# Two down products of the last early shared group interleaved with the first expert pairs, and two transfers queued further back

## What was changed

TensorE leaves the last two down products of group 3 out of the group and does one in step 0 and one in step 1 of the pairs, each behind the turns of the pair. VectorE's closing of that group (it waits for the sums, and adds them to `xy`) moves behind its split of pair 1. On the sync queue, the store of group 3 moves from ahead of all pair steps to step 1, behind the load of pair 3. The load of group 5's tokens moves from there to step 35, the last pair's turn.

```diff
@@ sync
             for half in range(2):
                 load_pair(half * 2 * P, half)
-            store_job(sp, BEFORE - 1)
-            load_tokens(sp, BEFORE + 1)
 
             def step(k, q, m):
                 if there(m, -2):
                     wait_for(sp, xb_turned, m + 1)
                     load_pair(m * 2 * P + 4 * P, q % 2)
+                if isinstance(m, int) and m == 1:
+                    store_job(sp, BEFORE - 1)
+                if isinstance(m, int) and m == PAIRS - 1:
+                    load_tokens(sp, BEFORE + 1)
                 if there(m, 3):
@@ vector
                 low(n, SH_CHUNKS - 1)
-
+                if n != BEFORE - 1:
+                    close(n, j)
+
+            def close(n, j):
                 xy_n = xy_of[jobs[j][3]]
                 loaded(dve, j)
...
                                       xbt_h[:, q, :, :], ALU.subtract).then_inc(xb_low, 1)
+                if isinstance(m, int) and m == 1:
+                    close(BEFORE - 1, BEFORE - 1)
                 if there(m, 1):
@@ tensor
                     if c >= 2:
                         down(n, c - 2)
-                down(n, SH_CHUNKS - 2)
-                down(n, SH_CHUNKS - 1)
+                if n != BEFORE - 1:
+                    down(n, SH_CHUNKS - 2)
+                    down(n, SH_CHUNKS - 1)
...
                     ins_.then_inc(xb_turned, 1)
+                if isinstance(m, int) and m < 2:
+                    down(BEFORE - 1, SH_CHUNKS - 2 + m)
                 if there(m, 1):
```

## What the kernel has to compute

```python
x = x + tanh(g_xattn[0]) * xattn(layernorm(x), ctx)
xf = layernorm(x).reshape(-1, 256)
probs = softmax(xf @ gate_w.T)
top_p, top_i = top_k(probs, 2)
combine = zeros((n, 8)).at[arange(n)[:, None], top_i].set(top_p)
h = silu(einsum('nc,efc->enf', xf, expert_fc1)) * einsum('nc,efc->enf', xf, expert_fc2)
y = einsum('ne,enc->nc', combine, einsum('enf,ecf->enc', h, expert_proj))
shared = silu(xf @ shared_fc1.T) * (xf @ shared_fc2.T) @ shared_proj.T
x = x + tanh(g_ffn[0]) * (y + sigmoid(xf @ shared_gate_w.T) * shared)
```

## Where the time went without the edit

| what | value |
|---|---|
| median of three runs | 1168.38 us |
| the profiled execution's own time | 1167.33 us |
| its span in the trace | 1165.6 us |
| PE busy | 1090.0 us (94%) |
| DVE, ACT, POOL busy | 827.3, 680.8, 683.3 us |
| mean granted TensorE clock | 0.975 of full speed |

### One profiled run, no edit

The page is one execution under the profiler, slowest core; times in us unless marked ns, Lnnn a source line. Parts: engine busy times, 40 slices in busy tenths (PEclk is TensorE's granted clock), DMA queues, the critical chain, the costliest instruction groups (busy, mean ns, idle before and its releaser), DMA issues. The chain is left out here.

```text
span 1165.6 us, 27434 instructions
## 1 busy us (share of the span) xinstructions
PE 1090.0 (94%) x8498; PEld 963.3 (83%) x8499; DVE 827.3 (71%) x1718; ACT 680.8 (58%) x2324; POOL 683.3 (59%) x881
## 2 busy tenths in 40 slices
PE   5899999999999999999999999848999799999997
PEld 3688888888888888888888888737877799998886
DVE  5878878887887887888788787647444556663666
ACT  5667775776776677677667767422244355553222
POOL 4677776777777677777767777532765000003773
PEclk9899999999999999999999999769999899999999
DMA  8111211121121112112111211154676444444664
GB/s 290 36 43 47 62 61 46 42 78 42 46 68 53 46 46 74 43 45 72 48 46 51 69 38 34 37 166 156 214 250 214 132 136 131 133 128 141 203 208 127
DMA packets 103152, 113.72 MB, mean 98 GB/s; under 512 B 10169, under 2 KB 90434, under 8 KB 102722
## 3 DMA queue, kind: packets, MB, share of 16 engines
q1 hardware_dynamic: 89666, 87.89, 24.1%
q0 software_dynamic: 6144, 16.79, 4.3%
q10 hardware_dynamic: 7296, 8.46, 2.4%
HBM read 62.76 MB, written 50.33 MB: 97 GB/s over the span
## 5 line engine op out<-in xcount | busy, mean ns | idle before, releaser
L399 ACT ACTIVATE sq_junk<-qk 128x128 bf16<-128x128 f32 x640 | 188.5, 298 | 58.3 <-DVE qk L541 58.0
L1204 POOL DMA_INDIRECT ex_all<-sorted_y,slot x64 | 66.3, 1036 | 185.7 <-DMA sorted_y<-raw_p 166.5
L343 POOL TENSOR_TENSOR rnorm<-meansq,neg_half 128x4 f32<-128x4 f32 x160 | 161.5, 1010 | 12.5
L62 PE MATMUL yb<-wo_h,ot_h 128*128 128x256 f32 x512 | 155.6, 304 | 12.6 <-DVE ot_l L648 12.6
L528 DVE TENSOR_TENSOR qt_l<-turn,qt_h 128x512 f16<-128x512 f32 x128 | 85.6, 689 | 89.1 <-ACT qt_h L489 89.1
L64 PE MATMUL yb<-wo_h,ot_l 128*128 128x256 f32 x512 | 145.2, 284 | 0.0
L63 PE MATMUL yb<-wo_l,ot_h 128*128 128x256 f32 x512 | 144.7, 283 | 0.0
L348 POOL TENSOR_TENSOR qk<-qk,rnorm 128x512 f32<-128x512 f32 x128 | 133.2, 1040 | 10.0
L325 POOL TENSOR_TENSOR probs<-probs,row_max 128x512 f32<-128x512 f32 x64 | 68.9, 1076 | 98.9 <-DVE row_max L565 98.9
L399 ACT ACTIVATION_READ_ACCUMULATOR sq_junk<-qk 128x1 f32 x640 | 121.5, 190 | 0.0
L541 DVE TENSOR_TENSOR qk<-work,bias 128x512 f32<-128x512 f32 x160 | 105.9, 679 | 18.5 <-PE work L64 18.5
(11 more groups left out here) (217 smaller groups left out, 3465.3 us busy)
## 6 DMA issues: line engine op xcount, KB each, us to landing
sorted_x<-zeros SPq DMA_DIRECT2D x32, 288.0 KB, 2.7
raw_p<-sorted_x SPq DMA_DIRECT2D x36, 256.0 KB, 2.8
sorted_y<-raw_p SPq DMA_DIRECT2D x36, 256.0 KB, 2.2
xt<-in_x_dram SPq DMA_DIRECT2D x32, 128.0 KB, 2.2
ct<-in_ctx_dram SPq DMA_DIRECT2D x32, 128.0 KB, 2.2
xr<-in_x_dram SPq DMA_DIRECT2D x32, 128.0 KB, 2.0
x_scratch<-x SPq DMA_DIRECT2D x32, 128.0 KB, 1.7
x_scratch<-xn SPq DMA_DIRECT2D x32, 128.0 KB, 1.8
```

The source lines that it names most:

```text
L62: eng.matmul(out, stat_hi, mov_hi, start=first, stop=False)
L343: pool.tensor_tensor(rnorm[:, s], meansq[:, s], neg_half[:, s], ALU.pow).then_inc(rn_ready, 1)
L399: ins_ = act.activation(sq_junk[:, col:col + HD], qk[:, col:col + HD], ACT.Square, scale=1.0 / QK_GAIN, accum_out=sumsq[:, 4 * j + h:4 * j ...
```

## A guess before measuring

The prediction took the pair stage to be bound by TensorE. Its terms, 4.5 + 2.0 - 0.6 - 0.2 = 5.7 us of gain, led to a forecast of 1162.7 us, range 1160 to 1167.

## On the chip

Faster: a run takes 0.56% less time than it did.

The changed kernel takes 1162.74 us (median of six runs, 1159.24 to 1164.38), against 1170.06 us for six runs of the kernel before. The medians are 7.3 us apart. The ratio estimated from the runs is 0.9944 (95% interval 0.9929 to 0.9959), or 6.6 us less, and the text goes by this ratio. The changed kernel's time lies inside the stated range.

What follows compares the result with a forecast made beforehand.

Steps and rivals of the forecast that it cites:

- the pair stage is bound by TensorE, and keeps what is gained at its start: Pair stage: TensorE is busy for all 30 us from 930 to 960 us, so time gained at the start is kept.
- the third pair's turns start 4.5 us sooner: Start of the pair stage: pair 2 lands near 910, its turns start at about 912.4 instead of 916.89, 4.5 us sooner.
- a full clock gives 2.0 us more: From pair 2's to pair 3's turns: if the clock stays up, the 5.28 us shrink by about 2 us.
- VectorE's closing takes back 0.6 us: Start of the pair stage: VectorE's closing now stands ahead of pair 0's hidden values, taking off 0.6 us.
- the interleaved down products bring little: First pair steps: chunk 4's fills the 1.72 us gap, chunk 5's nothing; first up products at about 910.4, hardly earlier.
- 1.7 was forecast: Before pair 0's turns: TensorE waits about 1.7 us for pair 0 to land, after its earlier down products.
- the landing, given as 906.6 us: First pair load: pair 0 estimated to land at 906.6, from issue at 903.71 and a median load of 2.8 us.
- the tokens cost 0.2 us at their new place: Step 35 of the pairs: group 5's tokens meet an unhurried queue there, counted as a 0.2 us loss.

## Afterwards

### Why the prediction was right

The main cause of the 6.6 us is that the load of the third expert pair (pair 2, counted from 0) no longer stands in the sync queue behind a store that waits and 1 MB of tokens. With only these two transfers moved, and the order of work on TensorE and VectorE left as before, the kernel took 1165.13 us against 1171.71 us (ratio 0.9946, interval 0.9929 to 0.9962), and the whole change has 0.9944. With only the order on TensorE and VectorE changed it took 1174.3 us, a ratio of 1.002 (1.0006 to 1.0033).

**That the pair stage is bound by TensorE, and keeps what is gained at its start.** Right. The fourth pair's turns (TensorE's transposes of its tokens) start 6.86 us sooner after the first pair load, and the first group behind the 36 pairs starts 6.89 us sooner.

**That the third pair's turns start 4.5 us sooner.** Right: 4.91 us (8.27 us after the first pair load instead of 13.18). In the kernel before, that load was issued at 911.48, behind the store and the tokens, and TensorE got it at 916.89, or 5.4 us later; a pair load has a median of 2.8 us. So there were two costs, the place in the queue and the transfers beside the load. With the tokens alone moved away, the load went out 1.6 us sooner and TensorE got it 4.3 us after its issue; the fourth pair's turns then came 5.11 us sooner, of 6.77 us with the store moved too. The store was not moved alone.

In the kernel before, nothing left the sync queue between the second pair's load and the end of VectorE's closing of group 3 (its adding of the sums to `xy`) at 909.45 us, and the store went out at 909.48. On this first cost, the Trainium skill (DMA: Bandwidth & Descriptors, section "Anatomy of one DMA — SWDGE (gpsimd) path") says that DMA engines don't wait on semaphores, and that a wait happens on the issuing sequencer before dispatch. That section is about transfers issued by GpSimd; for the sync queue the trace agrees with it. On the second, the Trainium skill (the same page, section "Issuing engines are not separate DMA queues") says that transfers of all issuing engines run and interleave on the same 16 DMA engines. No run here put the tokens on another queue.

**That a full clock gives 2.0 us more.** Right in kind and underrated by 0.4 us. In the kernel before, the granted clock was 0.50 from 916 to 922 us, which is the lower level (1.2 of 2.4 GHz), after a wait of 4.14 us; the third pair's turns and up products took 5.28 us to the fourth pair's turns. With 24 extra transposes ahead of the third pair's turns, or 34 that filled most of both gaps of TensorE there, the same work took 2.86 us at full clock, with the load landing no sooner: 2.42 us. The 34 left the transfers as they were (266 GB/s against 270 from 912 to 918 us) and the clock was full throughout, so the transfers alone don't lower the clock, and with most of the idle time filled it did not fall there. Each of these two kernels ran once. The Trainium skill (TensorE: Matmul & The Clock Gate, section "HAM oscillation — how this bites in real kernels") describes the same, a matmul engine that waits for a transfer and resumes at the lower clock; these runs agree.

**That VectorE's closing takes back 0.6 us.** Right, 0.5 us. In the changed kernel the 1.65 us of VectorE's closing stand ahead of the first pair's hidden values, TensorE waits for those for 0.26 us, and the fourth pair's turns follow the third's by 3.33 us; with the queue alone changed it is 2.80 us.

**That the interleaved down products bring little.** Right, and the runs sharpen it. TensorE first stands still for 1.51 us until the first pair lands (1.7 was forecast; the landing, given as 906.6 us, is 906.5 by its two numbers, 903.71 and 2.8, and nothing hangs on that), then the down product fills the 1.72 us gap ahead of the second pair's turns. The third pair's turns come 0.62 us sooner than with the queue alone, and VectorE's closing takes 0.53 us of it back: 0.09 us are left. No comparison of medians here can show that it is worth having.

**That the tokens cost 0.2 us at their new place.** Not settled. From the next group's first up product to the end of the span, the profiled execution of the changed kernel takes 104.84 us and that of the kernel before 103.58 us. These 1.26 us can't be put on the tokens. The kernel before with extra transposes ahead of the third pair's turns has its tokens where they were, and takes 104.26 us with 24 of them and 105.85 us with 34. The clock differs there as well: over that group's first 10 us it is 0.83 before and 1.00 after, and over the last 20 us of the span 0.97 before and 0.84 after.

The first gather starts 4.98 us behind the next group's first up product instead of 3.03, and VectorE waits 2.7 us for gathers, where the kernel before shows no such wait among its longest. The kernel with only TensorE's and VectorE's order changed has its tokens where they were, and shows 4.89 us. In its trace the first up product is at 1066.67 us, and the gather follows:

```profile
1071.56 0.99 POOL L1204 DMA_INDIRECT ex_all<-sorted_y,slot  x1 [172.07 <-DMA sorted_y<-raw_p]
```

With the 24 extra transposes the distance is 3.11 us and with the 34 it is 3.10, and VectorE waits 2.7 us for gathers in the latter too, again with the tokens in the old place. The gathers wait for the last pair store, and this explains the distance: from issue to landing the store takes 2.3 us in the kernel before and 2.4 us with the extra transposes, but 4.2 us in the changed kernel and 4.1 us with only TensorE's and VectorE's order changed. Why it lands later in some kernels, no run here tells. The place of the tokens within the pair stage was not varied.

The sum was 5.7 us, the pair stage gave 6.9, and the ratio of the times 6.6 (4.8 to 8.3 by the interval). The terms that were too small, 4.5 for 4.9 and 2.0 for 2.4, make up most of the difference. That the median of 1162.74 us lies 0.04 us from the forecast 1162.7 is luck: the forecast counted its gain from 1168.38 us, the median of three runs of the kernel before, and six runs of it have 1170.06 us.

### What to carry to other kernels

Look at what stands ahead of a load in an in-order queue, above all where a pipeline starts: a store that waits for an engine holds back every load behind it, and a large load that nobody needs soon takes bandwidth from the small one that TensorE waits for. Then price such a wait with the clock: here 4.1 us of idle time cost another 2.4 us at half speed. A reordering of the compute that delays what the queue waits for has to come with the queue's reordering; alone it cost 3.0 us in the pair stage.

### What was not expected of the hardware

Moving the tokens alone shortened the wait from 4.14 to 1.41 us, and the clock then didn't fall at all, so a 2.7 us earlier landing gave 5.1 us. And in the kernel before with 24 extra transposes ahead of the third pair's turns the clock was at the lower level already from about 912 us, behind the 1.71 us gap, though the same gap in the kernel before was followed by a full clock (1.00 from 906 to 912 us, and still at 912 to 914). With most of this gap filled as well it stayed full. A second place shows the same. In the last 6 us ahead of the first group behind the pairs, TensorE is busy for 3.84 us in both kernels, with the same gaps (0.53, 0.89 and 0.73 us) and a full clock. Over the next 4 us the clock is 0.57 before and 1.00 after, so that the group's first up product takes 0.62 us before and 0.47 us after. The change doesn't account for it: the kernel with only TensorE's and VectorE's order changed has the low clock there too, and the kernel before with extra transposes has the full one. The same gaps thus needn't have the same clock behind them in each execution.
